# First token and channel mixing ahead of the weight products, the wait for x moved to the first residual addition, and filler matmuls in the preparing chain

### What is the reference?

```python
# convolution block: x is (32, 32, 16, 25); vertex mixing, then channel mixing
x = concat([x[:, :h], einsum('bctv,vw->bctw', x[:, h:], A_flat)], axis=1)
x = concat([einsum('bctv,vw->bctw', x[:, :h], A_intra),
            einsum('bctv,vw->bctw', x[:, h:], A_inter)], axis=1)
Al = abs(A_learned); d = maximum(Al.sum(axis=1), 1e-06) ** (-0.5)
An = d[:, None] * Al * d[None, :]
y = relu(bn(einsum('oc,bctv->botv', Wgc, x + einsum('bctv,vw->bctw', x, An)), bn_gc))
# four branches of y (1x1 products, dilated temporal taps, max pool), concatenated
x = relu(concat([b1, b2, b3, b4], axis=1) + res)
# attention block, with t the tokens of x
t = t + attention(layernorm(t))      # Q = (t rot) Wq^T, K = (t ent) Wk^T, V = t Wv^T
# recurrent block
t = t + ffn(layernorm(t))            # batch norm over W t, then a scan with sigmoid and V^T
```

### What was edited?

TensorE's stream: the products rot·Wq and ent·Wk, with the wait for the late constants (`late_in`), go from before the first token mixing to behind the first channel mixing. The first taps, not the first channel mixing, wait for `prep_done`. Ten 100x100 float32 matmuls on the zeroed padding of `zp` stand ahead of the chain, and two more behind each of four places in it. VectorE's stream: the six batch-norm operations move up among the chain's steps and signal `bn_ready`, for which ScalarE now waits; the first `y_copy` goes ahead of the copies of `aq`; the wait for x stands before the first `add_x` and no longer before the first `y_copy`.

```diff
@@ -206,6 +206,7 @@
         CREDIT1 = 1
         CREDIT_DMA = 16
         OUT_G = 2
+        WARM_FIRST, WARM = 10, 2
         SLOT = HALF
         PRIMED = 3 * SLOT
         PRIME_ORDER = (0, 4, 1, 5, 2, 6)
@@ -411,7 +412,7 @@
             nc.scalar.activation(dln, dmax, ACT.Ln).then_inc(act_c, 1)
             act.wait_ge(act_c, 3)
             nc.scalar.activation(dcol, dln, ACT.Exp, scale=-0.5).then_inc(act_c, 1)
-            act.wait_ge(prep_done, 1)
+            act.wait_ge(bn_ready, 1)
 
             def y_relu(i):
                 for par in range(2):
@@ -625,24 +626,21 @@
             link(nc.vector.tensor_scalar(dmax, rowsum, 1e-6, None, ALU.max))
             dve.wait_ge(act_c, 4)
             link(nc.vector.tensor_scalar(dd, c_("ident", MT)[:, 0:MT], dcol, None, ALU.mult))
+            link(nc.vector.tensor_tensor(bn_s, bn_r, c_("bn_g"), ALU.mult))
+            link(nc.vector.tensor_tensor(bn_ms, bn_s, c_("bn_m"), ALU.mult))
+            link(nc.vector.tensor_tensor(bn_h, c_("bn_b"), bn_ms, ALU.subtract))
             dve.wait_ge(pe_c, 1)
             link(nc.vector.scalar_tensor_tensor(out=ia, in0=ps[0:MT, 2, 0:MT], scalar=dcol,
                                                 in1=c_("ident", MT)[:, 0:MT], op0=ALU.mult, op1=ALU.add))
+            link(nc.vector.tensor_tensor(bn_h2, bn_h, c_("keep"), ALU.mult))
+            link(nc.vector.tensor_tensor(bn_s, bn_s, c_("keep"), ALU.mult))
+            link(nc.vector.tensor_tensor(bn_s2, bn_s, c_("pass"), ALU.add))
+            dve.sem_inc(bn_ready, 1)
             dve.wait_ge(pe_c, 3)
             nc.vector.tensor_copy(mlo[:, 0, :], ps[0:MT, 2, 0:MT])
             link(nc.vector.tensor_copy(t2, ps[0:MT, 3, 0:MT]))
             dve.wait_ge(pe_c, 4)
             nc.vector.tensor_copy(mlo[:, 1, :], ps[0:MT, 0, 0:MT]).then_inc(mlo_ready, 1)
-            link(nc.vector.tensor_tensor(bn_s, bn_r, c_("bn_g"), ALU.mult))
-            link(nc.vector.tensor_tensor(bn_ms, bn_s, c_("bn_m"), ALU.mult))
-            link(nc.vector.tensor_tensor(bn_h, c_("bn_b"), bn_ms, ALU.subtract))
-
-            link(nc.vector.tensor_tensor(bn_h2, bn_h, c_("keep"), ALU.mult))
-            link(nc.vector.tensor_tensor(bn_s, bn_s, c_("keep"), ALU.mult))
-            link(nc.vector.tensor_tensor(bn_s2, bn_s, c_("pass"), ALU.add))
-            dve.wait_ge(pe_c, 6)
-            nc.vector.tensor_copy(aq[:, 0, :], ps[:, 6, 0:P])
-            nc.vector.tensor_copy(aq[:, 1, :], ps[:, 7, 0:P]).then_inc(prep_done, 1)
             dve.wait_ge(zeroed, 4)
 
             def y_copy(i):
@@ -705,11 +703,14 @@
                         nc.vector.tensor_tensor(p[par][:, slots[2], :], r[par], p[par][:, slots[1], :],
                                                 ALU.subtract).then_inc(parts_ready, 1)
 
-            dve.wait_ge(x_in, 16)
             y_copy(0)
+            dve.wait_ge(pe_c, 6)
+            nc.vector.tensor_copy(aq[:, 0, :], ps[:, 6, 0:P])
+            nc.vector.tensor_copy(aq[:, 1, :], ps[:, 7, 0:P]).then_inc(prep_done, 1)
             tap_inputs(0)
             dve.wait_ge(wc_done, 1)
             nc.vector.tensor_copy(wc[:, :], ps[:, 5, 0:P]).then_inc(wc_ready, 1)
+            dve.wait_ge(x_in, 16)
             add_x(0)
             for i in range(PAIRS - 1):
                 y_copy(i + 1)
@@ -907,16 +908,26 @@
                 pe.sem_inc(s, CREDIT)
             pe.sem_inc(e_ready, CREDIT1)
 
+            def warm():
+
+                mm_(ps[0:PAD, 4, 0:PAD], zp[0][:, 0:PAD], zp[0][:, 0:PAD], start=True, stop=True)
+
+            pe.wait_ge(zeroed, 1)
+            for _ in range(WARM_FIRST):
+                warm()
             pe.wait_ge(dve_c, 2)
             mm_(ps[0:MT, 2, 0:MT], t2, dd, start=True, stop=True).then_inc(pe_c, 1)
-            pe.wait_ge(dve_c, 3)
+            for _ in range(WARM):
+                warm()
+            pe.wait_ge(dve_c, 6)
             mm_(ps[0:MT, 2, 0:MT], c_("intraT", MT), ia, start=True, stop=True).then_inc(pe_c, 1)
             mm_(ps[0:MT, 3, 0:MT], c_("interT", MT), ia, start=True, stop=True).then_inc(pe_c, 1)
-            pe.wait_ge(dve_c, 4)
+            for _ in range(WARM):
+                warm()
+            pe.wait_ge(dve_c, 10)
             mm_(ps[0:MT, 0, 0:MT], c_("flatT", MT), t2, start=True, stop=True).then_inc(pe_c, 1)
-            pe.wait_ge(late_in, 16)
-            mm_(ps[:, 6, 0:P], c_("rotT"), c_("wqT"), start=True, stop=True).then_inc(pe_c, 1)
-            mm_(ps[:, 7, 0:P], c_("entT"), c_("wkT"), start=True, stop=True).then_inc(pe_c, 1)
+            for _ in range(WARM):
+                warm()
             pe.wait_ge(mlo_ready, 1)
 
             def mix_v(i):
@@ -1020,10 +1031,13 @@
                     last.then_inc(e_done, 1)
 
             mix_v(0)
-            pe.wait_ge(prep_done, 1)
+            pe.wait_ge(late_in, 16)
             mix_c(0)
+            mm_(ps[:, 6, 0:P], c_("rotT"), c_("wqT"), start=True, stop=True).then_inc(pe_c, 1)
+            mm_(ps[:, 7, 0:P], c_("entT"), c_("wkT"), start=True, stop=True).then_inc(pe_c, 1)
             mm_(ps[:, 5, 0:P], c_("center"), c_("wT"), start=True, stop=True).then_inc(wc_done, 1)
             branches(0)
+            pe.wait_ge(prep_done, 1)
             taps(0)
             for i in range(PAIRS - 1):
                 mix_v(i + 1)
```

More of the change, by code:

```diff
@@ L177, in build @@
         operands_in = [sem("operands_in0"), sem("operands_in1")]
-        zeroed, abs_done, dve_c, act_c, pe_c, mlo_ready, prep_done = (
-            sem(n) for n in ("zeroed", "abs_done", "dve_c", "act_c", "pe_c", "mlo_ready", "prep_done"))
+        zeroed, abs_done, dve_c, act_c, pe_c, mlo_ready, prep_done, bn_ready = (
+            sem(n) for n in ("zeroed", "abs_done", "dve_c", "act_c", "pe_c", "mlo_ready", "prep_done", "bn_ready"))
         (v_mixed, y0_ready, mixed, y_ready, branched, zp_ready, mx_ready, u_ready, u_act, pooled, tapped, ts_ready,
```

### What did one profiled run look like?

How to read it: one execution, slowest core, us unless ns; L and a number is a source line. 1 busy time by engine, 2 the same in 40 slices (tenths; PEclk the granted TensorE clock), 3 DMA queues, 4 the chain that set the end, 5 groups by cost and what they waited for, 6 DMA issues and landing times. The chain is left out here.

```text
span 227.7 us, 3379 instructions
## 1 busy us (share of the span) xinstructions
PE 196.7 (86%) x1150; PEld 96.0 (42%) x1150; DVE 161.2 (71%) x294; ACT 169.7 (75%) x307; POOL 28.7 (13%) x44
## 2 busy tenths in 40 slices
PE   0686999999999797979699999999999998599960
PEld 0562646545555443413234343434343423266640
DVE  0327819999999763894958497877777795576980
ACT  4028299789779698996988999999999974365640
POOL 6000000091060053080101010101010000000000
PEclk9997999999999999979999999999999999889995
DMA  6940020089799349199631607080800000000016
GB/s 188 370 135 3 3 72 1 1 227 296 194 259 340 100 146 304 42 353 252 173 79 40 179 10 212 0 219 0 219 3 0 3 0 0 0 3 3 0 50 241
DMA packets 26885, 26.87 MB, mean 118 GB/s; under 512 B 1550, under 2 KB 25806, under 8 KB 26740
## 3 DMA queue, kind: packets, MB, share of 16 engines
q1 hardware_dynamic: 26868, 26.64, 39.9%
HBM read 14.74 MB, written 11.88 MB: 117 GB/s over the span
## 5 line engine op out<-in xcount | busy, mean ns | idle before, releaser
L510 ACT ACTIVATE arena<-ps 128x800 f32<-128x800 f32 (+1 forms) x56 | 44.5, 797 | 6.9 <-PE ps L1053 4.6
L517 ACT ACTIVATE arena<-arena 128x800 f32<-128x800 f32 (+1 forms) x56 | 46.4, 831 | 0.0
L1053 PE MATMUL ps<-qa,ka 128*128 128x400 bf16 (+1 forms) x128 | 35.4, 340 | 3.6 <-ACT arena L510 2.0
L1053 PE MATMUL ps<-qb,kb 96*128 96x400 bf16 (+1 forms) x128 | 35.4, 339 | 0.0
L742 DVE TENSOR_TENSOR psum<-arena 128x400 f32<-128x400 f32 x32 | 19.6, 612 | 13.8 <-ACT arena L517 13.8
L742 DVE TENSOR_TENSOR psum<-psum,arena 128x400 f32<-128x400 f32 x32 | 19.5, 610 | 7.5 <-ACT arena L517 6.2
L1053 PEld LDWEIGHTS ps<-qa,ka 128*128 128x128 bf16 (+1 forms) x128 | 10.4, 97 | 27.6 <-ACT arena L510 12.5
L1086 PE MATMUL ps<-arena,vb 128*32 128x400 f32 x192 | 21.6, 525 | 0.2 <-issue 0.2
L751 DVE RECIPROCAL arena<-ps 128x400 f32<-128x400 f32 x7 | 18.6, 2650 | 0.0
L664 DVE COPY arena<-arena 32x400 f32<-32x400 f32 x48 | 17.2, 358 | 0.9
L587 ACT ACTIVATE yb<-ps 128x160 f32<-128x160 f32 x36 | 11.0, 305 | 8.0 <-PE ps L1170 6.7
(11 more groups left out here) (146 smaller groups left out, 354.3 us busy)
## 6 DMA issues: line engine op xcount, KB each, us to landing
dka<-arena SPq DMA_DIRECT2D x16, 200.0 KB, 3.1
dqa<-arena SPq DMA_DIRECT2D x16, 200.0 KB, 3.2
ka<-dka SPq DMA_DIRECT2D x8, 400.0 KB
qa<-dqa SPq DMA_DIRECT2D x8, 400.0 KB
arena<-x_tok SPq DMA_DIRECT2D x4, 400.0 KB
t<-x SPq DMA_DIRECT2D x1, 1600.0 KB, 11.7
dkb<-arena SPq DMA_DIRECT2D x8, 200.0 KB, 3.5
dqb<-arena SPq DMA_DIRECT2D x8, 200.0 KB, 3.7
```

The source lines that it names most:

```text
L510: nc.scalar.activation(prob[par][:, lo:hi, :], ps[:, o:o + hi - lo, 0:N], ACT.Exp, scale=2.0).then_inc(e1_done, 1)
L517: nc.scalar.activation(p, p, ACT.Exp).then_inc(p_ready, 1)
L1053: last = mm_(ps[row:row + keys, bank, 0:N], kk[par][0:rows, b, o:o + keys], qq[par][0:rows, b, :], start=first, stop=not first, skip_group ...
```

### How fast was the old version?

| what | value |
|---|---|
| time, median of 3 runs | 230.27 us (228.68 to 230.61) |
| profiled execution | 229.49 us, span 227.7 us |
| granted TensorE clock, mean | 0.965 |
| busy share: PE, ACT, DVE | 86%, 75%, 71% |
| PE busy between 0 and 5.7 us | 0.00 us |
| PE busy between 5.7 and 10.9 us | 3.43 us |
| x (1600 KB) | issued at 2.05 us, landed 11.7 us later |
| channel mixing of the first pair begins | 14.59 us |
| granted clock from 20.1 to 26 us | 0.71 |

### What happened to the run time?

Faster: a run takes 1.6% less time than it did.

| what | value |
|---|---|
| changed kernel, median of 20 runs | 227.72 us (224.82 to 229.62) |
| kernel before, 20 runs beside it | 230.67 us (228.68 to 236.19) |
| ratio to before, 95% interval | 0.9843 [0.9813, 0.9873] |
| the same two kernels measured once more, ratio | 0.9888 [0.9842, 0.9934] |
| profiled execution | 227.03 us, span 225.2 us (before 229.49 us, 227.7 us) |

The ratios compare fast executions with fast ones and leave out the slowest. The two ratios put the change at 1.1% and 1.6%, some 2.6 and 3.6 us of 230.3 us.

What follows compares the result with a forecast made beforehand. One chain was taken to set the head's time, from mixing matrices through token mixing, copy and channel mixing to taps. Terms 1.3 + 0.8 + 1.0 - 0.4 = 2.7 us off 230.27 gave 227.6 us, range 226.0 to 229.5.

Steps and rivals of the forecast that it cites:

- Token mixing starts earlier: Head, TensorE: token mixing of the first pair starts at about 9.6 us instead of 10.92; 1.3 us removed.
- The copy no longer waits for x: Head, VectorE: copy follows the first half of token mixing, so channel mixing starts with its end; 0.8 us removed.
- Full pace by the fillers: Head, TensorE: fillers bring full pace at about 9.5 us; up to 1.27 us off token mixing, say 1.0.
- The sum by terms added freely: Whole kernel: 1.3 + 0.8 + 1.0 - 0.4 = 2.7 us off 230.27.
- its slower case: Fillers don't speed TensorE, delay the chain 0.4 us at four places, channel mixing runs slow (1.2 us): about 231.4 us.
- The weight products: Between channel mixing and branches: two weight products add 0.8 us for four instructions, 0.4 of it on the path.
- Should carry through to the end nearly whole: Later pairs: TensorE busy 12.46 and VectorE 11.64 of 13.00 us, so an earlier head lasts nearly whole to the end.

### Why the prediction's number was right and not all of its steps were

**The main cause.** The kernel is faster because its head is shorter: the first pair's channel mixing starts at 10.82 us instead of 14.59 us. Three holds fall together: TensorE no longer waits for the late constants and computes no weight product ahead of token mixing; VectorE no longer waits for x ahead of its first copy; and the fillers have TensorE at full pace when the chain begins. The changed kernel took 227.72 us, ratio 0.9843 [0.9813, 0.9873]. With the wait for x alone put back, the time was that of the kernel before, ratio 1.0009 [0.9967, 1.0050]. With the new order and no fillers it was 0.9955 [0.9913, 0.9998], with the fillers added to the kernel before and nothing else changed 0.9947 [0.9903, 0.9991]. With the new order and only the ten fillers ahead of the chain it was 0.9900 [0.9861, 0.9939]. So it is shown that the gain needs the move of the wait for x. How the rest divides between order and fillers is less firm: one profile stands for each, and the profile with ten fillers has a slow head though its kernel is faster.

**The total.** The prediction said 227.6 us, 2.7 us less than the 230.27 us it started from. The measured median is 227.72 us, 2.95 us less than the 230.67 us of the kernel before beside it. In the profiled executions two misses nearly cancel. The sum had the head too small: the lead was 3.44 us where the branches start. And it had no loss behind it: 2.5 us of span were left at the end. That these two cancel is luck.

**Token mixing starts earlier (said: 1.3 us).** It measured 1.85 us, 10.92 to 9.07. The waiting for constants and the two products are 1.40 us of it (1.45 us between the matrices' end and token mixing, now 0.05). The remaining 0.45 us is the chain, which the sum left at its old length: from ScalarE's first instruction to the finished matrices it took 5.49 us before and 4.64 us after, as its products took 0.42 us instead of 0.65. The early constants came 0.40 us later in that execution, or the term would have been larger. Full pace was expected at about 9.5 us; the chain's first product, at 6.12 us, had it already.

**The copy no longer waits for x (said: 0.8 us).** From the end of token mixing to channel mixing it was 0.81 us before and is 0.16 us now: 0.65 us. That the row named TensorE as the releaser, while x landed at the same moment, was read rightly. With the fillers alone, token mixing ended earlier and the same row named the transfer of x, with 1.98 us of idle time.

**Full pace by the fillers (said: 1.0 of 1.27 us).** Token mixing took 1.59 us instead of 2.86: the whole 1.27 us. The Trainium skill, page "TensorE: Matmul & The Clock Gate", section "Part 1: The HAM clock gate", says that the array is at 1.2 GHz by default and activity releases it to 2.4 GHz; the trace agrees in the two paces of one and the same work, 2.86 and 1.59 us.

**The sum by terms added freely.** In the traces this step failed. The order was put at 1.3 and 0.8 us whatever the fillers do, the fillers at 1.0 us on top. With the order alone channel mixing did start 1.96 us earlier, at 12.63 us, but took 3.04 us instead of 1.58, and the second pair started at 25.98 us against 26.08. Early work that runs at half pace was no gain in that trace. The prediction had this only in its slower case. The timed runs neither bear this out nor exclude it: order alone and fillers alone gave 1.0 and 1.2 us, each within 1.0 us either way, and both at once gave 3.6 us (2.9 to 4.3) or, measured once more, 2.6 us (1.5 to 3.6).

**The weight products (said: 0.4 us on the path).** The lead is 3.77 us at channel mixing and 3.44 us at the branches: 0.33 us.

**"Should carry through to the end nearly whole".** This step failed. The second pair starts 3.81 us earlier (22.27 against 26.08 us), of which some 0.27 us are a fall of the granted clock in the kernel before. The span ends 2.5 us earlier. Ahead of its copy of the last keys ScalarE waits for the stores of the pair before, and is released only 3.15 us earlier; behind that wait TensorE was busy 0.96 of 3 us, its granted clock fell to 0.52, and four instructions took 3.00 us instead of 1.58. At the first scores the lead was 1.78 us. Both profiles of the changed kernel and that with thirteen fillers show this, with 2.00 to 2.04 us of idle time ahead of it. That the idle time is the cause isn't shown: with the wait for x put back it was 2.11 us and the instructions took 1.58 us. With the order alone it was 1.41 us and they took 2.44 us. The cause of the fall stays open; that the loss needs an early head is excluded, as it also came with the fillers alone (2.94 us).

### What carries over to other kernels?

Price moved work at the pace of its new place, not of its old one: in the trace with the order alone, channel mixing came 1.96 us earlier and took 1.46 us longer. Look for a second hold that ends at the same moment as the releaser that a row names; with one of them taken away, the other can hold the whole gain, as x did here. Follow a lead made at the head to the last wait for a transfer: here it shrank there from 3.81 to 3.15 us. And compare the granted clock of both profiles stage by stage before a difference is put down to the change: a fall in one of them moved these leads by 0.27 and 1.4 us.

### What did the runs show of the hardware?

The granted clock in the records doesn't tell of the slow start: in the kernel before it is 1.00 from 9.5 to 12.7 us, while token mixing runs at 2.86 us against 1.59 later. Falls in mid-kernel are recorded, 0.50 to 0.52 with matmul groups of twice the length. The pace has to be read from the duration of equal work.

When full pace comes is not fixed by the instructions alone. Behind the same ten fillers (20 instructions in 3.62 or 3.63 us) the chain's first product took 0.42 us in both profiles of the changed kernel, but 0.65 or 0.66 us with the fillers alone, with the ten alone and with the wait for x put back, in which TensorE's work up to there is the same. The idle time ahead of that product doesn't sort them: 1.25 and 1.19 us where it took 0.42 us, 0.88, 1.16 and 1.30 us where it took 0.65 or 0.66 us. With thirteen fillers the pace doubled among the last of them, at about 5.2 us. The Trainium skill says on the page "TensorE: Matmul & The Clock Gate", section "Part 1: The HAM clock gate", that the moment of the transition varies from run to run, as the monitor isn't restarted with the kernel. That agrees with the spread over kernels; two equal profiles of the changed kernel neither show nor exclude it. Which of the timed runs had which head stays open.

Idle time of TensorE ahead of a fall doesn't sort the falls either. At the last keys, idle times of 2.00, 2.00, 2.04 and 2.64 us were followed by products of twice the length, one of 1.41 us by products partly slow, and 1.23, 1.38 and 2.11 us by none.
